# GpSimd's pack copies made to wait for VectorE's, row outputs kept in the step of their weighing, and x reloaded later in the last head

## The chip, the cores and the metric

The kernel runs on one core of a Trainium2 chip. Times are microseconds of device time of one execution; the measure is their median over the runs.

## What is computed

x is 2048 x 256, adj a 2048 x 2048 matrix of zeros and ones. The first layer is attention over eight heads, masked by the graph; the second is a graph convolution.

```
h = relu(layernorm(x));  A = max(adj, I)
q, k, v = h Wq[i], h Wk[i], h Wv[i]          (head i, 64 wide)
s = q k' / 8 + 0.01 I - 1e16 (1 - A)
x = x + sum_i softmax(s) v Wo[i]
h = relu(layernorm(x));  d = (adj.sum(1) + 1e-8) ** -0.5
out = x + ((d adj d) h) W' + b
```

Products run in fp16 with a high and a low part for each operand that needs it, so that an attention weight, once exponentiated, is split in two before it meets the values.

## The kernel before

The engines run five programs written out by hand, bound by semaphores. The attention is laid out on steps: 16 a head, 128 in all, and the last head's loop runs on to step 32 for the output projection. Each head's 2048 queries are worked in two ways. The second 1024 ("columns") are done transposed: TensorE (PE) makes scores (L1247 to L1249), ScalarE (ACT) takes the exponential (L708) and the high part (L712), the low part comes from GpSimd (POOL) in even steps (L592) and from VectorE (DVE) in odd ones (`low`, L1061), and two steps later PE weighs the values with both (`weigh`, L1270 to L1274). The first 1024 queries ("rows") come one tile of 128 every even step: PE makes its scores in two halves (L1174, L1178), DVE adds the mask and takes the maximum (`drain`, L888), ACT does the exponential and the high part (L636, L645) one and two steps later, POOL subtracts for the low part in step +3 in two halves (`row_low`, L555), SyncE (SP) transposes the high part by DMA in step +3 (L441) and the low part in step +4 (L447), and PE weighs the row in step +7 (`weigh_row`, L1214 to L1216). DVE's `keep_row` (L909, L911) takes the weighed row out of PSUM in step +8. The row's probabilities have two buffers: L888 of a half waits for POOL's L555 on the same half of two rows before. The low part has one buffer: L555 waits for the transpose of the row before.

In between, PE fills two auxiliary PSUM buffers in turn, and DVE drains them in the same order: two "row" jobs in each even step, two "max" jobs (L1163, drained by L871) in each odd one, and for the next head the projection of queries and keys in two halves of 1024 nodes, ("proj", h, 0) in step 0 and ("proj", h, 1) in step 3, the values in step 10 and two small "crow" jobs (L1184). A fill waits until the job two places before it has been drained.

A projection's half is drained into split_hi and split_lo (L850, L852) and copied from there into the packed operands: DVE's `pack` makes three copies of 64 x 1024 fp16 (L830 to L832) at the ends of steps 1 and 4, and POOL's `pack_second` three others (L567, L569, L572) in steps 2 and 4, behind its L592 of the same step. Neither waits for the other. The drain of the second half waits for both engines' copies of the first.

In each step DVE's order is: `keep_row`, the drain of the first job, `low`, the drain of the second, `evacuate` (the column block's output, L951 and L957, in steps 1 and 9), the drains that are left, `pack`. PE's `weigh` of a new column block (in steps 2 and 10) waits until every row weighed so far has been kept, since the two share PSUM banks.

In the last head SP also brings back, in steps 6, 8, 10 and 12, the four quarters of x that the residual of the output projection needs (L512, 512 KB each), and in steps 7 and 9 half of the other heads' outputs (L464, 896 KB each); the transposes of the rows share its queue. DVE waits for all four quarters of x once, ahead of the first residual in step 17.

Of the kernel before, what the change touches and what calls it, by code (L numbers as in the profile page):

```python
# [7 lines left out]
ROW_TILES = 8  # L8
STREAMED_ROWS = (2, 5, 7)
FIRST_COLS = 5  # L10
TO_EXP, TO_HI, TO_LOW, TO_TURN_HI, TO_TURN_LO, TO_WEIGH, TO_KEEP = 1, 2, 3, 3, 4, 7, 8
OUT_STEP = 16
STREAMS = 3
OUT_ORDER = (8, 9, 10, 11, 0, 1, 2, 3, 12, 13, 14, 15, 4, 5, 6, 7)
# [38 lines left out]
def adj_preln_kernel(nc, x, adj, Wks, Wqs, Wvs, Wo, W1, b1, out):  # L53
# [52 lines left out]
    def rows_at(g, stage):  # L106

        return [r for r in range(RT) if ROW_STEP[r] + stage == g]

    USES = sorted([(row_step(h, t, ST), "row", h, t) for h in range(H) for t in STREAMED]  # L110
                  + [(max_step(h, c, ST), "max", h, c) for h in range(H) for c in range(NCT)
# [15 lines left out]
    def out_index(s):  # L127

        return s - OUT_STEP if OUT_STEP <= s < OUT_STEP + NT else None
# [18 lines left out]
    with ctx:  # L148
# [6 lines left out]
        def sem(name):  # L155
            return ctx.enter_context(nc.semaphore(name))
# [46 lines left out]
        def half_done(h, i): return 4 + 6 * (h - 1) + 3 * i if h >= 1 else 2 * i  # L203
# [133 lines left out]
        head_stored = [sem(f"head_stored{i}") for i in range(NB)]  # L337
        heads_again = [sem(f"heads_again{i}") for i in range(2)]
        resident_stored = sem("resident_stored")
        x_again = sem("x_again")  # L340
        out_stored = sem("out_stored")
        consts = sem("consts")
        order_dve = sem("order_dve")
# [58 lines left out]
        def _(sp):  # L402
# [80 lines left out]
            for h in range(H):  # L483
                for s in range(ST if h < H - 1 else LAST_STEPS):
                    g = ST * h + s
                    if h == 0 and s < len(RESIDENT):
                        store_resident(s)
                    for r in rows_at(g, TO_TURN_LO):
                        turn_low(r)
                    for r in rows_at(g, TO_TURN_HI):  # L490
                        turn_high(r)
                    for n in loads_at(g):
                        load_mask(n)
                    if s == 15 and h < H - 1:
                        store_head(h, 0)
                    if s == 7 and h >= 1:
                        store_head(h - 1, 1)
                    if s == 10 and h < H - 1:
                        store_head(h, CB0)
                    if s == 2 and h >= 1:  # L500
                        store_head(h - 1, CB0 + 1)
                    if h == H - 2 and s == 8:
                        sp.wait_ge(aux_done, job("proj", H - 1, 1) + 1)
                        sp.dma_start(wo, Wo.rearrange("h k d -> (h k) d").rearrange("(c p) d -> p c d", p=P))\
                            .then_inc(late_loaded, 16)
                        sp.dma_start(w1_in, W1.rearrange("(t p) d -> p t d", p=P)).then_inc(late_loaded, 16)
                        sp.dma_start(bias, b1.rearrange("(a d) -> a d", a=1).to_broadcast([P, D]))\
                            .then_inc(late_loaded, 16)
                    if h == H - 1 and s in (6, 8, 10, 12):
                        part = slice((s - 6) // 2 * TB, (s - 4) // 2 * TB)  # L510
                        sp.wait_ge(scores_ready, (H - 1) * ST)
                        sp.dma_start(x2[:, part, :], x_rows[:, part, :]).then_inc(x_again, 16)  # L512
                    if h == H - 1 and s in (7, 9):
                        heads_back(kept_first, 0, (s - 7) // 2)
                    if h == H - 1 and s == 15:
                        sp.wait_ge(aux_done, ROWS_DONE)
                        sp.wait_ge(resident_stored, 16 * len(RESIDENT))
                    if h == H - 1 and s in (15, 17):
                        heads_back(kept_last, 1, (s - 15) // 2)
# [13 lines left out]
        def _(pool):  # L533
# [24 lines left out]
            def pack_second(h, i):  # L558

                par, cols = h % 2, slice(i * HALF, (i + 1) * HALF)  # L560
                pool.wait_ge(aux_done, job("proj", h, i) + 1)
                if h >= 1:
                    pool.wait_ge(lo_pool, lo_count(ST * (h - 1) + 2 + 2 * i))
                if i == 0 and h > 1:
                    pool.wait_ge(scores_ready, (h - 1) * ST)
                done = half_done(h, i)
                g_.tensor_copy(qB(par)[0:64, cols], split_hi[0:64, :]).then_inc(packs_half, 1)  # L567
                pool.wait_ge(packs_half, done + 1)
                g_.tensor_copy(kB(par)[0:64, cols], split_lo[64:128, :]).then_inc(packs_half, 1)  # L569
                pool.wait_ge(packs_half, done + 2)  # L570
                if h >= 1:
                    g_.tensor_copy(qA(par)[64:128, cols], split_lo[0:64, :]).then_inc(packs_half, 1)  # L572
                    pool.wait_ge(packs_half, done + 3)
# [162 lines left out]
        def _(dve):  # L736
# [162 lines left out]
            def keep_row(r):  # L899

                h, t = r // NR, r % NR
                bank, _ = row_bank(ROW_STEP[r] + TO_WEIGH)
                dve.wait_ge(row_weighed, r + 1)
                if 1 <= h < H - 1:
                    dve.wait_ge(head_stored[t // TB], 16 * h)
                if r == RT - NR // 2:
                    dve.wait_ge(resident_stored, 16 * len(RESIDENT))
                dst = head_out[:, t, :] if h < H - 1 else last_out(t, 1)[:, 0, :]
                link(v.reciprocal(row_rec[:, :], row_sum[:, t:t + 1]))  # L909
                settle()  # L910
                v.tensor_scalar(dst, acc_ps[:, bank, 0:KD], row_rec[:, 0:1], None, ALU.mult).then_inc(row_kept, 1)  # L911
# [151 lines left out]
            for h in range(H):  # L1063
                last = h == H - 1
                for s in range(LAST_STEPS if last else ST):
                    n = ST * h + s
                    jobs = JOBS_AT[n] if s < ST else []
                    for r in rows_at(n, TO_KEEP):
                        keep_row(r)
                    for one in jobs[0:1]:  # L1070
                        drain(*one)
                    if 1 <= s <= ST and not pool_step(s - 1):
                        low(n - 1)
                    elif s == 0 and h >= 1:
                        low(n - 1)
                    for one in jobs[1:2]:
                        drain(*one)
                    if LAG <= s < ST + LAG and (s - LAG) % MP == MP - 1:
                        dve.wait_ge(pv_done, n - LAG + 1)
                        evacuate(h, (s - LAG) // MP)  # L1080
                    if s == LAG - 1 and h >= 1:
                        dve.wait_ge(pv_done, h * ST)
                        evacuate(h - 1, NCB - 1)
                    for k in splits_at(s) if last else ():
                        split_heads(k)
                    if last and out_index(s - 1) is not None:
                        if out_index(s - 1) == 0:
                            dve.wait_ge(x_again, 64)
                        residual(out_index(s - 1))
                    for one in jobs[2:]:  # L1090
                        drain(*one)
                    if not last and s in PACK_AT:
                        pack(h + 1, *PACK_AT[s])
                    if last:
                        last_head(s)
# [19 lines left out]
        def _(pe):  # L1115
# [84 lines left out]

            def weigh_row(r):

                bank, col_block = row_bank(ROW_STEP[r] + TO_WEIGH)
                par = r // NR % 2
                pe.wait_ge(hi_turned[r % 2], 16 * (r // 2 + 1))
                for half in range(2):
                    pe.wait_ge(lo_turned[half][r % 2], 16 * (r // 2 + 1))
                if r >= 1:
                    pe.wait_ge(row_kept, r)
                if col_block >= 1:  # L1210
                    pe.wait_ge(acc_used, col_block)
                dst = acc_ps[:, bank, 0:KD]
                for t in range(NT):
                    m.matmul(dst, turned_hi(r)[:, t, :], values[:, par, t, KD:2 * KD], start=(t == 0), stop=False)  # L1214
                    m.matmul(dst, turned_hi(r)[:, t, :], values[:, par, t, 0:KD], start=False, stop=False)  # L1215
                    last = m.matmul(dst, turned_lo(r)[:, t, :], values[:, par, t, KD:2 * KD],  # L1216
                                    start=False, stop=(t == NT - 1))
                last.then_inc(row_weighed, 1)
                rows_weighed["n"] += 1
# [116 lines left out]
            for h in range(H):  # L1336
                last_one = h == H - 1
                for s in range(LAST_STEPS if last_one else ST):
# [5 lines left out]
                        fill(*one)  # L1344
                    if s < ST:
                        scores(h, s, 1)
                    for r in rows_at(n, TO_WEIGH):
                        weigh_row(r)
                    if last_one and out_index(s) is not None:
                        transpose_heads(out_index(s))  # L1350
# [80 lines left out]
```

## Time and profile before

| what | us |
|---|---|
| median of 3 runs | 849.17 |
| lowest and highest | 844.02, 850.32 |
| the profiled execution | 841.5 |
| its span | 839.8 |

The profiled execution took 1.7 us more than its span, which is what lies ahead of the first and behind the last instruction. A row of a timeline names start, duration, engine, line, what is written and read, how many instructions are merged, and in brackets the idle time before it and what ended it. The eight heads begin 80.6 to 82.4 us apart but for the first; what follows the attention takes the last 120 us.

### The profile page before, as it was taken

To read this page: it belongs to the slowest core of one execution; us is meant where nothing else is said; L and a number is where in the kernel's file an instruction comes from. 1 tells how busy PE (TensorE), PEld (TensorE's weight loads), DVE (VectorE), ACT (ScalarE), POOL (GpSimd) and SP (SyncE) were. 2 spreads that over 40 slices of the span, in tenths; PEclk is the share of its full clock that TensorE was granted. 3 is DMA by queue.
4 is the path that set the end of the run, shared out by engine and by line. 5 is a ranking of instruction groups with operands and counts; after the bars stand their busy time and mean duration, and the time that the engine had idled before them with its cause. 6 is when DMAs were issued, how large, how long until landed. Compare 5 with 4: busy or idle time off the path is not lost.

```text
span 839.8 us, 22584 instructions
## 1 busy us (share of the span) xinstructions
PE 734.7 (87%) x9486; PEld 471.8 (56%) x9572; DVE 651.5 (78%) x1212; ACT 593.6 (71%) x558; POOL 509.1 (61%) x275
## 2 busy tenths in 40 slices
PE   2568889988988999899989998999899988589898
PEld 2334456555655665566547655665566655566455
DVE  7897888888788888878887879887887877565702
ACT  5876678777876887678767976886788988444310
POOL 1101776678568766866687668667867878833200
PEclk9768999999999999999999999999999999899999
DMA  9997679999987899789979996998899999882002
GB/s 282 389 425 284 174 176 189 197 158 180 197 189 169 163 204 198 157 161 205 203 152 188 192 200 153 179 210 177 167 212 224 210 233 218 189 152 50 1 26 76
DMA packets 332197, 157.59 MB, mean 188 GB/s; under 512 B 308288, under 2 KB 317376, under 8 KB 330048
## 3 DMA queue, kind: packets, MB, share of 16 engines
q1 hardware_dynamic: 332096, 156.14, 85.4%
q8 instruction: 76, 1.25, 0.6%
q14 instruction: 25, 0.20, 0.1%
HBM read 70.65 MB, written 14.16 MB: 101 GB/s over the span
## 4 chain that ended last, share of the span: by engine, by line
PE 59%; DVE 15%; POOL 9%; issue 6%; DMA 5%; ACT 4%; SPq 2%; DVEq 0%; POOLq 0%; ACTq 0%
PE aux_ps L1163 5%; PE aux_ps L1144 5%; POOL work L555 5%; PE aux_ps L1174 5%; DMA work<-work 4%; DVE work L888 4%; PE scores_ps L1247 4%; PE scores_ps L1248 4%; PE aux_ps L1178 4%; PE aux_ps L1316 3%; PE acc_ps L1216 3%; PE acc_ps L1214 3%; PE acc_ps L1215 3%; PE scores_ps L1249 3%; PE acc_ps L1270 2%
## 5 line engine op out<-in xcount | busy, mean ns | idle before, releaser
L555 POOL TENSOR_TENSOR work<-work 128x1024 f16<-128x1024 f32 x128 | 272.0, 2145 | 30.6 <-DMA work<-work 28.9
L592 POOL TENSOR_TENSOR work<-work 128x1024 f16<-128x1024 f32 x64 | 154.4, 2412 | 134.8 <-ACT work L712 134.7
L708 ACT ACTIVATE work<-scores_ps 128x1024 f32<-128x1024 f32 x128 | 130.5, 1020 | 124.3 <-PE scores_ps L1249 113.2
L871 DVE CUSTOM_DVE_ANT_0 aux_ps<-aux_ps,masks 128x1024 f32<-128x1024 f32 x120 | 147.0, 1232 | 53.3 <-PE aux_ps L1163 52.9
L888 DVE CUSTOM_DVE_ANT_0 work<-aux_ps,masks 128x1024 f32<-128x1024 f32 x128 | 156.0, 1219 | 20.5 <-POOL work L555 12.1
L712 ACT ACTIVATE work<-work 128x1024 f16<-128x1024 f32 x128 | 135.3, 1057 | 11.6
L1270 PE MATMUL acc_ps<-values,work 128*128 128x65 f16 x1024 | 122.6, 195 | 14.3 <-DVE head_out L911 7.4
L636 ACT ACTIVATE work<-work,row_shift 128x2048 f32<-128x2048 f32 x64 | 127.2, 1987 | 0.0
L1274 PE MATMUL acc_ps<-values,work 128*128 128x65 f16 x1024 | 122.9, 197 | 0.0
L1272 PE MATMUL acc_ps<-values,work 128*128 128x64 f16 x1024 | 122.3, 194 | 0.0
L1270 PEld LDWEIGHTS acc_ps<-values,work 128*128 128x128 f16 x1024 | 98.4, 100 | 41.4 <-issue 13.6
L645 ACT ACTIVATE work<-work 128x2048 f16<-128x2048 f32 x64 | 121.2, 1894 | 0.0
L1174 PE MATMUL aux_ps<-packs 128*128 128x512 f16 x256 | 99.3, 388 | 20.8 <-DVE cmax L871 17.5
L1272 PEld LDWEIGHTS acc_ps<-values,work 128*128 128x128 f16 x1024 | 97.4, 98 | 21.7 <-issue 2.1
L1214 PE MATMUL acc_ps<-values,work 128*128 128x64 f16 x1024 | 100.5, 192 | 3.2 <-DVE masks L911 3.2
L1163 PE MATMUL aux_ps<-packs 128*128 128x512 f16 x256 | 79.9, 395 | 25.1 <-DVE row_max L888 10.9
L1214 PEld LDWEIGHTS acc_ps<-values,work 128*128 128x128 f16 x1024 | 94.6, 99 | 11.3 <-issue 4.2
L1216 PE MATMUL acc_ps<-values,work 128*128 128x64 f16 x1024 | 100.7, 194 | 0.0
L1215 PE MATMUL acc_ps<-values,work 128*128 128x64 f16 x1024 | 100.5, 193 | 0.0
L1178 PE MATMUL aux_ps<-packs 65*128 65x512 f16 x256 | 99.3, 388 | 0.0
L1247 PE MATMUL scores_ps<-packs 128*128 128x512 f16 x256 | 98.0, 383 | 1.4 <-ACT mask_T L629 0.8
L1248 PE MATMUL scores_ps<-packs 65*128 65x512 f16 x256 | 98.4, 384 | 0.0
(168 smaller groups left out, 1438.1 us busy)
## 6 DMA issues: line engine op xcount, KB each, us to landing
masks<-mask_rows SPq DMA_DIRECT2D x83, 512.0 KB, 4.3
work<-in_adj_dram SPq DMA_DIRECT2D x16, 1024.0 KB, 8.6
mask_rows<-packs SPq DMA_DIRECT2D x8, 512.0 KB, 6.8
mask_rows<-masks SPq DMA_DIRECT2D x8, 512.0 KB, 5.8
heads_kept<-head_out SPq DMA_DIRECT2D x28, 128.0 KB, 4.2
work<-work SPq DMA_TRANSPOSE x192, 4.3
work<-in_x_dram SPq DMA_DIRECT2D x4, 512.0 KB, 5.4
packs<-in_x_dram SPq DMA_DIRECT2D x4, 512.0 KB, 4.5
```

What stands on the lines that cost most here:

```text
L555: g_.tensor_tensor(row_lo_sb[:, cols], row_prob(r)[:, cols], row_hi_sb(r)[:, cols], ALU.subtract).then_inc(row_lo, 1)
L592: g_.tensor_tensor(prob_lo(n), prob(s), prob_hi(n), ALU.subtract).then_inc(lo_pool, 1)
L712: a.activation(prob_hi(n), prob(s), ACT.Copy).then_inc(hi_done, 1)
L871: v.tensor_tensor_reduce(out=aux_flat(n), in0=aux_flat(n), in1=rows[:, half * HALF:(half + 1) * HALF], scale=1.0, scalar=-3e38, op0=ALU.ad ...
L888: v.tensor_tensor_reduce(out=row_prob(r)[:, cols], in0=aux_flat(n), in1=mask_rows("row", h, t)[:, cols], scale=1.0, scalar=-3e38, op0=ALU. ...
L1174: m.matmul(ps[:, c, :], qA(par)[:, q:q + P], kA(par)[:, k0:k0 + QB], start=True, stop=False)
L1178: last = m.matmul(ps[:, c, :], qB(par)[0:65, q:q + P], kB(par)[0:65, k0:k0 + QB], start=False, stop=True)
L1214: m.matmul(dst, turned_hi(r)[:, t, :], values[:, par, t, KD:2 * KD], start=(t == 0), stop=False)
L1247: m.matmul(dst, kA(par)[:, k], qA(par)[:, q], start=True, stop=False)
L1248: m.matmul(dst, kB(par)[0:65, k], qB(par)[0:65, q], start=False, stop=False)
L1270: m.matmul(acc(b)[:, u, 0:KD + 1], prob_hi(n)[:, cols], values[:, par, t, KD:VW], start=(t == 0 and u == 0), stop=False, skip_group_check= ...
L1272: m.matmul(acc(b)[:, u, 0:KD], prob_hi(n)[:, cols], values[:, par, t, 0:KD], start=False, stop=False, skip_group_check=True)
```

## The change

Three edits. `pack_second` waits, for every head but the first, until DVE's `pack` of the same half is done (packs_ready). Rows weighed in a step of a head but the last are kept in the same step, behind `evacuate` and ahead of the drains that are left and of `pack`; those weighed in the last head are kept at the start of the next step, as all were before. And the quarters of x are loaded in steps 12, 14, 16 and 18 of the last head, in the order in which the output projection goes through them (GROUPS: 2, 0, 3, 1), each with its own semaphore, for which DVE waits ahead of the quarter's first residual. The table LATER is empty.

```diff
-TO_EXP, ..., TO_WEIGH, TO_KEEP = 1, 2, 3, 3, 4, 7, 8
+TO_EXP, ..., TO_WEIGH = 1, 2, 3, 3, 4, 7
...
+    LATER = {}
+    def weigh_step(r):
+        return ROW_STEP[r] + TO_WEIGH + LATER.get(r, 0)
+    def weighed_at(g):
+        return [r for r in range(RT) if weigh_step(r) == g]
+    def kept_at(g):
+        return [r for r in range(RT) if weigh_step(r) + (weigh_step(r) >= ST * (H - 1)) == g]
...
-                    if h == H - 1 and s in (6, 8, 10, 12):
-                        part = slice((s - 6) // 2 * TB, (s - 4) // 2 * TB)
+                    if h == H - 1 and s in (12, 14, 16, 18):
+                        b = GROUPS[(s - 12) // 2]
                         sp.wait_ge(scores_ready, (H - 1) * ST)
-                        sp.dma_start(x2[:, part, :], x_rows[:, part, :]).then_inc(x_again, 16)
+                        sp.dma_start(x2[:, b * TB:(b + 1) * TB, :], x_rows[:, b * TB:(b + 1) * TB, :])\
+                            .then_inc(x_again[b], 16)
...
                 if i == 0 and h > 1:
                     pool.wait_ge(scores_ready, (h - 1) * ST)
+                if h >= 1:
+                    pool.wait_ge(packs_ready, 2 * h + i + 1)
                 done = half_done(h, i)
...
-                    for r in rows_at(n, TO_KEEP):
+                    for r in kept_at(n) if last else ():
                         keep_row(r)
...
                         evacuate(h - 1, NCB - 1)
+                    for r in kept_at(n) if not last else ():
+                        keep_row(r)
...
-                        if out_index(s - 1) == 0:
-                            dve.wait_ge(x_again, 64)
+                        if out_index(s - 1) % TB == 0:
+                            dve.wait_ge(x_again[GROUPS[out_index(s - 1) // TB]], 16)
                         residual(out_index(s - 1))
...
-                    for r in rows_at(n, TO_WEIGH):
+                    for r in weighed_at(n):
                         weigh_row(r)
```

## Rows read from the trace of the kernel before

**Rows 1.** Busy time of the engines on the page: time, share, instructions.

```profile
PE 734.7 (87%) x9486; PEld 471.8 (56%) x9572; DVE 651.5 (78%) x1212; ACT 593.6 (71%) x558; POOL 509.1 (61%) x275
```

**Rows 2.** Waits of the whole run: who for whom, total us, times, longest.

```profile
POOL work L555 <- DMA work<-work: 28.9, 25, 3.4
PE aux_ps L1174 <- DVE cmax L871: 17.5, 7, 3.0
PE acc_ps L1270 <- DVE head_out L911: 7.4, 6, 1.4
```

**Rows 3.** Timeline of VectorE in head 1, steps 1 to 6.

```profile
168.26 0.42 DVE L832 COPY packs<-split_hi 64x1024 f16<-64x1024 f16 x1
168.72 0.16 DVE L909 RECIPROCAL row_rec<-row_sum 128x1 f32<-128x1 f32 x1
...
179.36 1.22 DVE L852 SCALAR_TENSOR_TENSOR split_lo<-aux_ps,split_hi 128x1024 f16<-128x1024 f32 x1
180.50 0.15 DVE L909 RECIPROCAL row_rec<-row_sum 128x1 f32<-128x1 f32 x1
...
182.03 1.22 DVE L1061 TENSOR_TENSOR work<-work 128x1024 f16<-128x1024 f32 x1
...
184.62 0.92 DVE L830 COPY packs<-split_hi 64x1024 f16<-64x1024 f16 x1
...
186.73 1.17 DVE L832 COPY packs<-split_hi 64x1024 f16<-64x1024 f16 x1
187.94 1.23 DVE L871 CUSTOM_DVE_ANT_0 aux_ps<-aux_ps,masks 128x1024 f32<-128x1024 f32 x1
...
191.15 1.23 DVE L888 CUSTOM_DVE_ANT_0 work<-aux_ps,masks 128x1024 f32<-128x1024 f32 x1 [0.15 <-POOL work L555]
...
192.30 1.88 DVE L1061 TENSOR_TENSOR work<-work 128x1024 f16<-128x1024 f32 x1
```

**Rows 4.** Timeline of GpSimd in the same steps of head 1.

```profile
173.59 1.03 POOL L567 COPY packs<-split_hi 64x1024 f16<-64x1024 f16 x1
...
176.91 4.22 POOL L555 TENSOR_TENSOR work<-work 128x1024 f16<-128x1024 f32 x2
182.58 2.67 POOL L592 TENSOR_TENSOR work<-work 128x1024 f16<-128x1024 f32 x1 [1.46 <-ACT work L712]
185.39 1.05 POOL L567 COPY packs<-split_hi 64x1024 f16<-64x1024 f16 x1
...
188.88 4.22 POOL L555 TENSOR_TENSOR work<-work 128x1024 f16<-128x1024 f32 x2
```

**Rows 5.** Timeline of TensorE, head 1, steps 2, 6 and 7.

```profile
169.35 0.19 PE L1270 MATMUL acc_ps<-values,work 128*128 128x65 f16 x1 [1.20 <-DVE head_out L911]
...
189.28 0.39 PE L1174 MATMUL aux_ps<-packs 128*128 128x512 f16 x1 [2.42 <-DVE cmax L871]
...
192.57 0.38 PE L1184 MATMUL aux_ps<-id,c 128*1 128x128 f16 x4
...
195.38 0.39 PE L1163 MATMUL aux_ps<-packs 128*128 128x512 f16 x1 [1.66 <-DVE row_max L888]
```

**Rows 6.** Timeline of head 0, step 6, VectorE.

```profile
110.10 1.23 DVE L888 CUSTOM_DVE_ANT_0 work<-aux_ps,masks 128x1024 f32<-128x1024 f32 x1 [0.54 <-POOL work L555]
```

**Rows 7.** Windows by engine, head 3, step 7: length, busy us, clock, DMA share.

```profile
358.40:361.80 3.40, 3.40 (x34) 2.12 (x33) 2.00 (x3) 1.20 (x2) 3.40 (x3) 0.50 0.57 158
```

**Rows 8.** Timelines of SyncE, GpSimd and TensorE, last head, steps 8 to 13.

```profile
686.05 0.59 SPq L512 DMA_DIRECT2D packs<-in_x_dram  x1
...
687.31 4.22 POOL L555 TENSOR_TENSOR work<-work 128x1024 f16<-128x1024 f32 x2 [3.40 <-DMA work<-work]
...
697.67 2.13 POOL L555 TENSOR_TENSOR work<-work 128x1024 f16<-128x1024 f32 x1 [3.07 <-DMA work<-work]
...
692.66 0.20 PE L1270 MATMUL acc_ps<-values,work 128*128 128x65 f16 x1 [2.60 <-DVE work L1061]
...
703.04 0.20 PE L1270 MATMUL acc_ps<-values,work 128*128 128x65 f16 x1 [1.25 <-DVE work L1061]
```

More of the change, by code:

```diff
@@ L10 @@
 FIRST_COLS = 5
-TO_EXP, TO_HI, TO_LOW, TO_TURN_HI, TO_TURN_LO, TO_WEIGH, TO_KEEP = 1, 2, 3, 3, 4, 7, 8
+TO_EXP, TO_HI, TO_LOW, TO_TURN_HI, TO_TURN_LO, TO_WEIGH = 1, 2, 3, 3, 4, 7
 OUT_STEP = 16
@@ L339, in adj_preln_kernel @@
         resident_stored = sem("resident_stored")
-        x_again = sem("x_again")
+        x_again = [sem(f"x_again{b}") for b in range(NB)]
         out_stored = sem("out_stored")
@@ L901, in keep_row @@
                 h, t = r // NR, r % NR
-                bank, _ = row_bank(ROW_STEP[r] + TO_WEIGH)
+                bank, _ = row_bank(weigh_step(r))
                 dve.wait_ge(row_weighed, r + 1)
@@ L1201, in weigh_row @@
             def weigh_row(r):
-                bank, col_block = row_bank(ROW_STEP[r] + TO_WEIGH)
+                bank, col_block = row_bank(weigh_step(r))
                 par = r // NR % 2
```

## The prediction, made before the changed kernel was built

> **What bounds the kernel now.** I began with busy time: TensorE works 87% of the span and no other engine over 78% [rows 1], so a saving counts only where it ends an idle stretch of PE. The waits of the whole run come next. In the steady part of the heads two waits of PE name VectorE: seven waits before the row scores L1174 for the drain L871, 17.5 us in all, and six before the column weighing L1270 for `keep_row`, 7.4 us [rows 2]. GpSimd's row_low waits 28.9 us for DMA in 25 places, which hurts only where somebody then waits for GpSimd [rows 2]. The timelines of head 1 show the places: 1.20 us at step 2, 2.42 us at step 6, and 1.66 us at step 7, where PE waits for the drain L888 [rows 5]. The other heads repeat the first two within 0.6 us (7.4 / 6 = 1.23; 17.5 / 7 = 2.5). So both waits at which the change aims are real. The question is what is late next.
>
> **Part 1, the collision of copies (step 4, heads 0 to 6).** A DVE copy with GpSimd idle takes 0.42 us. In step 4 the three take 0.92, 1.17 and 1.17 (first and last in [rows 3]), from 184.62 to 187.90: 2.0 us more than three at 0.42. GpSimd's copies take 3.32 us from start to the next instruction without DVE's beside them (173.59 to 176.91) and 3.49 with them (185.39 to 188.88) [rows 4]. The starts read as taking turns: each instruction waits for the end of the other engine's. That holds for more than copies. DVE's `low` takes 1.22 us at 182.03, but 1.88 at 192.30, where it begins beside the end of GpSimd's L555 (188.88 + 4.22 = 193.10) and ends 1.08 after it [rows 3, 4]; GpSimd's L592, begun beside `low` at 182.58, takes 2.67, against some 2.1 for a half of L555 of the same size, and ends 2.0 after `low` (183.25) [rows 3, 4]. The Trainium skill, SBUF — State Buffer, section "Who interferes with whom", has the rule: VectorE and GpSimd share a pair of ports, and for an instruction of VectorE that needs both its ports, or reads two inputs in SBUF, whoever starts first holds it to the end. The trace agrees. By that rule alone the edit looks good; what speaks against it is the queue behind the wait.
>
> Behind `pack_second` on GpSimd stand L555 of step 5 and L592 of step 6; DVE's L888 of step 6 needs that L555's first half. In head 1 it started at 191.15 after 0.15 us of waiting for it [rows 3], just when the half ended (188.88 + 4.22 / 2 = 190.99) [rows 4]. GpSimd is as late as DVE here, so ending DVE's delay alone gives PE nothing beyond step 6.
>
> **Part 2, keep_row.** It costs DVE about 0.4 us (168.72 to the next instruction) wherever it stands. The order changes only in steps 1 and 3 of heads 1 to 6; elsewhere nothing stands between its old place and the new. In step 1 it now comes ahead of three copies, 1.3 us, so PE's 1.20 us at step 2 goes [rows 5]. PE stays 1.2 us ahead until step 4, since from step 3 on DVE and ACT wait for PE there. In step 3 keep_row falls into DVE's wait for the projection, so the drain L888 of step 4, now behind it, gains 0.4 us more.
>
> **The two together, head 1, on before's clock.** I work with the turns above.
> - DVE: L852 at 179.36 - 1.2 = 178.16; L888 follows 1.14 later, at 179.30; `low` at 180.44. GpSimd's L555 runs until 176.91 + 4.22 = 181.13, and nothing has moved it. So `low` ends 1.08 after that, at 182.2, where it would have taken 1.22. The first copy came 1.37 after `low` ended (184.62 against 183.25), so it stands at 183.57.
> - GpSimd: L592 waits for ACT, which follows PE: 182.58 - 1.2 = 181.38. It waits for `low` and ends 2.0 after it, at 184.2 [rows 4]. DVE's first copy waits for that, as it did before (182.58 + 2.67 = 185.25, copy ended at 185.54), and ends at 184.5; the others end at 185.35.
> - GpSimd's copies now start at 185.45, before 185.39. Undisturbed, they take 3.32: L555 at 188.77, before 188.88. Its half ends at 190.9, L888 starts at 191.04 instead of 191.15, and PE's max fill of step 7 comes 0.1 us sooner than 195.38 [rows 5].
>
> So DVE finishes its copies 2.5 us earlier and PE gets 0.1. Part 1 costs GpSimd 1.2 us of idling, and part 2 pays it. PE's wait at step 6 becomes one of 1.1 us there, and 2.3 us before the small fill L1184 (which needs L888 and stays near 192.3, [rows 5]) and 1.8 us at step 7. Six heads: 6 x 0.1 = 0.6 us less. The other bound: `low` at 180.44 is not held, then 0.65 less per head, 4 us in all.
>
> In head 0 there is no row to keep, so nothing pays. The pattern of copies is that of head 1, and DVE already waited 0.54 us for L555 [rows 6]. GpSimd's copies start when DVE's end: the first copy starts 0.77 before GpSimd's, takes 0.92, the others 0.86 together, plus 0.1: 1.1 later, less 0.17 of collision. I take +0.9 us.
>
> For the first halves (step 2) DVE's copies ended at 168.68, long before GpSimd's at 173.59 [rows 3, 4]: the wait costs nothing.
>
> **Part 3, x.** In the last head the loop over GpSimd and the transposes is the limit: L555 waits 3.40 and 3.07 us for the low part's transposes, and PE, behind `low` and L888, 2.60 and 1.25 [rows 8]. The quarters at steps 6, 8 and 10 stand between transposes, each holding SP for 0.6 us (686.05 to 686.74 for one) and loading the DMA engines. The fourth, at step 12, is there before and after. Lower bound of the gain: nothing, if the transposes are limited by their own time. By issue alone, 3 x 0.69 = 2.1 us. Upper bound: PE's idle time here, 2.60 + 1.25 = 3.9. I take 2.4, near the issue. The new places cost little: in step 14 the load stands ahead of one transpose of high parts, needed only three steps later; in steps 16 and 18 SP has waits to fill. Each quarter is there long before its first residual: four steps of the queue lie between. If that cover were gone, the price is one landing, under 5 us.
>
> **The clock.** PE's idle time of one head around steps 6 and 7 was 2.42 + 1.66 = 4.1 us [rows 5]; after, by the sum above, 1.1 + 2.3 + 1.8 = 5.2, with little work in between and nearer to step 7, from which on PE has no slack. In head 3 the stretch right behind the wait of step 7 was granted 0.50, the lower level of 1.2 GHz [rows 7]: 3.4 us, 1.7 us of work lost. Before, I find one head that paid this in full. After, I expect more, since the idle time now ends where the critical work begins: about three more heads at half of it or all, +3 us. Bounds: -1.7 (none) to 6 x 1.7 = +10. The Trainium skill, TensorE: Matmul & The Clock Gate, section "What's actually happening", says that an idle array falls to half rate; no sum here hangs on it.
>
> **The sum.** +0.9 - 0.6 - 2.4 + 3 = +0.9, against the profiled 841.5. The median of the runs, 849.17, is 7.7 above that execution; I add the change to the median: 850 us.
>
> **The rivals.**
> - VectorE's delay was the true bound, and GpSimd's L555 comes earlier than I reckon. For it: the waits name DVE, 17.5 us. Against: the 0.15 and 0.54 us of L888 waiting for L555. In full it gives 7 x 2.5 = 17.5 less, plus x: 849 - 20 = 829; at half, 839. Chance 0.16, for both.
> - The clock decides (the other sign). If PE, idle in steps 6 and 7, is granted half rate in every head's step 7, that is 6 heads more x 1.7 = 10, with the other terms +8 or more: 858. It decides once five heads pay in full. Chance 0.15.
> - The x edit does nothing, the transposes keeping their own pace: 849 + 3.3 = 852.5. Chance 0.12.
> - The forecast: DVE's wait goes and GpSimd's takes its place. Chance 0.57; its own range is 843 to 856.
>
> Chances: faster by over 1% (8.5 us, about what a measurement can tell from no change) 0.15: the first rival where it is more than half true. Slower by over 1% 0.13. Same 0.72. The range leaves out half of the first rival and the end of the second: 840 to 859.
>
> **What would show it.** After: copies L830 to L832 at 0.42 but for the first, 0.9, in step 4. No PE wait for L911 at step 2. The waits of L1174 for L871 fall from 2.4 to about 1 us, and new ones appear before L1184. L888 of step 6 waits more than 2 us for L555, seven times: this row decides. The distance from head to head stays at 80.5 to 82.5 us. In the last head L555's waits for DMA fall to 1 to 2 us. I am wrong if the heads stand 79 us apart or less, if L888 does not wait for L555, or if half-rate stretches fall on step 7 in most heads.

## The result, and the profile after

| | kernel before | changed kernel |
|---|---|---|
| median, us | 847.88 | 857.89 |
| lowest and highest | 844.02, 850.32 | 856.63, 858.92 |
| span of the profiled execution | 839.8 | 857.2 |

Each column has four runs. The ratio is 1.0122, 95% interval [1.0077, 1.0166]: the change costs 10 us. The forecast of no change to 1% missed it; the range (840 to 859) held it, near its upper end. The two profiled executions lie further apart, 17.4 us, since that of the kernel before is one of its fast ones.

The change moves the lines of the program. What was L888 (drain of a row) is now L905, L871 (drain of a max) is L888, L555 is L570, L592 is L609, L1061 is L1078, the copies L830 to L832 are L847 to L849 and GpSimd's are L584, L586, L589; the fills L1174, L1184 and L1163 are L1193, L1203 and L1182; `keep_row` ends in L928. In the kernels of the experiments the same lines stand up to three further up.

The waits of the whole run in the changed kernel, to be set beside [rows 2]:

```profile
DVE work L905 <- POOL work L570: 27.6, 14, 3.4
...
PE aux_ps L1203 <- DVE row_max L905: 16.5, 8, 2.3
PE aux_ps L1182 <- DVE row_max L905: 14.9, 15, 1.8
...
POOL packs L584 <- DVE packs L849: 9.2, 7, 1.3
...
PE aux_ps L1193 <- DVE cmax L888: 6.2, 7, 1.3
```

PE's seven waits before the row fill have shrunk from 17.5 to 6.2 us, and the six for `keep_row` in the steady heads, 7.4 us, are gone. In their place stand eight of 16.5 us before the small crow fill, and GpSimd's seven for VectorE's copies, 1.3 us each.

Head 1 on the three engines: VectorE, GpSimd, TensorE. Compare [rows 3 to 5].

```profile
188.18 0.92 DVE L847 COPY packs<-split_hi 64x1024 f16<-64x1024 f16 x1
189.12 0.42 DVE L848 COPY packs<-split_hi 64x1024 f16<-64x1024 f16 x1
189.55 0.42 DVE L849 COPY packs<-split_hi 64x1024 f16<-64x1024 f16 x1
190.01 1.23 DVE L888 CUSTOM_DVE_ANT_0 aux_ps<-aux_ps,masks 128x1024 f32<-128x1024 f32 x1
...
195.71 1.23 DVE L905 CUSTOM_DVE_ANT_0 work<-aux_ps,masks 128x1024 f32<-128x1024 f32 x1 [2.64 <-POOL work L570]
```

```profile
186.01 2.81 POOL L609 TENSOR_TENSOR work<-work 128x1024 f16<-128x1024 f32 x1 [0.27 <-ACT work L729]
190.13 1.03 POOL L584 COPY packs<-split_hi 64x1024 f16<-64x1024 f16 x1 [1.31 <-DVE packs L849]
...
193.44 4.22 POOL L570 TENSOR_TENSOR work<-work 128x1024 f16<-128x1024 f32 x2
```

```profile
191.35 0.39 PE L1193 MATMUL aux_ps<-packs 128*128 128x512 f16 x1 [0.81 <-DVE cmax L888]
...
197.00 0.37 PE L1203 MATMUL aux_ps<-id,c 128*1 128x128 f16 x2 [2.28 <-DVE row_max L905]
...
199.94 0.61 PE L1182 MATMUL aux_ps<-packs 128*128 128x512 f16 x1 [0.96 <-DVE row_max L905]
```

VectorE is through its copies 1.79 us after the first starts (3.28 before), and then idles 2.64 us until the half of L570 is there. From the first copy to that drain it is 195.71 - 188.18 = 7.53 us; before it was 6.53 [rows 3].

The granted clock, by windows (length; busy us of PE, PEld, DVE, ACT, POOL; clock; DMA share; GB/s), around that place in head 1 and at the same place in head 2:

```profile
193.00:196.40 3.40, 1.72 (x29) 1.11 (x27) 0.76 (x2) 3.16 (x3) 3.32 (x3) 1.00 0.64 177
196.40:199.80 3.40, 1.98 (x7) 0.57 (x7) 3.40 (x4) 0.72 (x1) 3.40 (x2) 0.51 0.71 133
199.80:203.20 3.40, 3.26 (x27) 1.89 (x28) 2.23 (x6) 0.91 (x1) 3.40 (x3) 0.50 0.63 175
```

```profile
281.80:285.20 3.40, 1.72 (x6) 0.56 (x5) 3.11 (x6) 0.00 (x0) 3.40 (x2) 0.50 0.79 160
285.20:288.60 3.40, 3.40 (x53) 2.85 (x52) 1.00 (x2) 2.34 (x3) 3.40 (x2) 0.50 0.22 86
```

PE is busy for 1.72 of 3.4 us, then it is granted 0.50 (1.2 GHz) for 6.8 us. The first half of this overlaps a wait; the second, where PE is busy 3.26 and 3.40 of 3.4 us, is work at half speed behind the last wait of step 7. The trace shows such a stretch in each of the seven heads 0 to 6. From ScalarE's first high part of one head (L712, now L729) to that of the next it is 85.1, 83.9, 82.7, 82.4, 83.3, 83.1, 83.0 us, against 81.7, 82.3, 80.6, 82.4, 80.6, 80.6, 81.7 before.

The kernel before has stretches of half clock near this place too, of 3.4 us, in five of the seven heads (0, 2, 3, 5, 6), but heads 2 and 5 take 80.6 us with one, as head 4 does without. In head 2 it falls between two waits of PE, and in head 3 behind the second of them. PE's fills of steps 6 and 7 in head 2 (half clock 273.0 to 276.5), and that of step 7 in head 3 (358.4 to 361.8):

```profile
271.55 0.39 PE L1174 MATMUL aux_ps<-packs 128*128 128x512 f16 x1 [2.42 <-DVE cmax L871]
...
277.64 0.60 PE L1163 MATMUL aux_ps<-packs 128*128 128x512 f16 x2
...
358.24 0.95 PE L1163 MATMUL aux_ps<-packs 128*128 128x512 f16 x2 [1.66 <-DVE row_max L888]
```

In head 2 the slower work only uses up the wait of step 7, which is gone; head 3 keeps the wait and pays behind it: 82.4 us. Head 1 is as long (82.3) at full clock: there L888 waits 1.1 us more for L555, which had waited for a transpose. So not every 2 us between heads is the clock.

Of the 17.4 us between the two profiled executions, 13.6 lie in heads 0 to 6, 1.2 ahead of them, and 2.6 behind the start of the last head. In windows, from the start of the last head to the first transpose of the output projection, and from there to the end:

```profile
655.60:731.70 76.10, 66.06 (x1028) 43.60 (x1024) 65.27 (x101) 69.90 (x63) 61.23 (x28) 0.98 1.10 207
731.70:857.20 125.50, 111.26 (x832) 73.37 (x832) 61.42 (x157) 33.11 (x45) 32.02 (x21) 0.93 0.38 86
```

Before, the two were 79.6 and 119.5 us: 3.5 us are won and 6.0 are lost, and the clock of the second part is 0.93 where it was 0.97.

### The profile page after: what moved, and what is told of

It is laid out like the page before. It is cut to its first block, busy times and chain, and to the rows that moved or that the text cites. A ratio compares the mean times of both kernels' runs of the same rounds, so it can differ in the third digit from the quotient of the medians.

```text
span 857.2 us, 22678 instructions
## 1 busy us (share of the span) xinstructions
PE 755.8 (88%) x9572; PEld 479.8 (56%) x9572; DVE 650.2 (76%) x1212; ACT 592.7 (69%) x558; POOL 512.4 (60%) x275
## 4 chain that ended last, share of the span: by engine, by line
PE 41%; DVE 16%; POOL 15%; DMA 11%; issue 8%; SPq 4%; ACT 4%; POOLq 0%; DVEq 0%; ACTq 0%
POOL work L570 8%; DMA work<-work 8%; DVE work L905 6%; PE aux_ps L1182 4%; PE aux_ps L1335 3%; PE scores_ps L1268 3%; POOL work L609 3%; PE scores_ps L1267 3%; PE scores_ps L1266 3%; PE acc_ps L1235 2%; PE acc_ps L1233 2%; PE acc_ps L1234 2%; PE aux_ps L1171 2%; PE aux_ps L1197 2%; PE aux_ps L1193 2%
## 5 line engine op out<-in xcount | busy, mean ns | idle before, releaser
L570 POOL TENSOR_TENSOR work<-work 128x1024 f16<-128x1024 f32 x128 | 271.6, 2141 | 28.0 <-DMA work<-work 26.6
L609 POOL TENSOR_TENSOR work<-work 128x1024 f16<-128x1024 f32 x64 | 158.6, 2478 | 138.5 <-ACT work L729 138.4
L888 DVE CUSTOM_DVE_ANT_0 aux_ps<-aux_ps,masks 128x1024 f32<-128x1024 f32 x120 | 146.8, 1234 | 57.3 <-PE aux_ps L1182 57.0
L905 DVE CUSTOM_DVE_ANT_0 work<-aux_ps,masks 128x1024 f32<-128x1024 f32 x128 | 156.0, 1219 | 35.0 <-POOL work L570 27.6
L729 ACT ACTIVATE work<-work 128x1024 f16<-128x1024 f32 x128 | 135.3, 1057 | 11.6
L1289 PE MATMUL acc_ps<-values,work 128*128 128x65 f16 x1024 | 120.6, 193 | 5.7 <-DVE work L1078 3.5
L1293 PE MATMUL acc_ps<-values,work 128*128 128x65 f16 x1024 | 121.1, 196 | 0.0
L1291 PE MATMUL acc_ps<-values,work 128*128 128x64 f16 x1024 | 120.4, 193 | 0.0
L1289 PEld LDWEIGHTS acc_ps<-values,work 128*128 128x128 f16 x1024 | 97.4, 99 | 30.8 <-issue 4.9
L1233 PE MATMUL acc_ps<-values,work 128*128 128x64 f16 x1024 | 107.4, 197 | 5.9 <-DVE masks L928 5.2
L1291 PEld LDWEIGHTS acc_ps<-values,work 128*128 128x128 f16 x1024 | 96.2, 97 | 20.6
L1233 PEld LDWEIGHTS acc_ps<-values,work 128*128 128x128 f16 x1024 | 98.8, 102 | 15.2 <-issue 8.8
L1235 PE MATMUL acc_ps<-values,work 128*128 128x64 f16 x1024 | 107.3, 199 | 0.0
L1234 PE MATMUL acc_ps<-values,work 128*128 128x64 f16 x1024 | 107.2, 198 | 0.0
L1182 PE MATMUL aux_ps<-packs 128*128 128x512 f16 x256 | 81.6, 402 | 28.5 <-DVE row_max L905 14.9
L1234 PEld LDWEIGHTS acc_ps<-values,work 128*128 128x128 f16 x1024 | 98.2, 100 | 8.3 <-issue 1.9
L1193 PE MATMUL aux_ps<-packs 128*128 128x512 f16 x256 | 97.0, 379 | 6.3 <-DVE cmax L888 6.2
L1267 PE MATMUL scores_ps<-packs 65*128 65x512 f16 x256 | 100.3, 392 | 0.0
```

The costliest lines, as they stand in the source:

```text
L570: g_.tensor_tensor(row_lo_sb[:, cols], row_prob(r)[:, cols], row_hi_sb(r)[:, cols], ALU.subtract).then_inc(row_lo, 1)
L609: g_.tensor_tensor(prob_lo(n), prob(s), prob_hi(n), ALU.subtract).then_inc(lo_pool, 1)
L729: a.activation(prob_hi(n), prob(s), ACT.Copy).then_inc(hi_done, 1)
L888: v.tensor_tensor_reduce(out=aux_flat(n), in0=aux_flat(n), in1=rows[:, half * HALF:(half + 1) * HALF], scale=1.0, scalar=-3e38, op0=ALU.ad ...
L905: v.tensor_tensor_reduce(out=row_prob(r)[:, cols], in0=aux_flat(n), in1=mask_rows("row", h, t)[:, cols], scale=1.0, scalar=-3e38, op0=ALU. ...
L1267: m.matmul(dst, kB(par)[0:65, k], qB(par)[0:65, q], start=False, stop=False)
```

## The experiments

The theories as they stood after the result. A, queue and clock: `keep_row` and the wait cancel in GpSimd's queue, and the loss comes from the idle time, which lies closer together and brings the half clock onto step 7. B, queue alone, the clock incidental. C, the reload of x makes the loss. Each ratio below is against the kernel before in the same job; medians of two changed kernels are compared only where they ran in one job.

**The wait alone.** The added wait, on the kernel before:

```diff
+                if h >= 1:
+                    pool.wait_ge(packs_ready, 2 * h + i + 1)
```

> Only GpSimd's wait for packs_ready is added to the kernel before. Theory A (queue and clock): GpSimd's copies of the second half start when VectorE's end, 1.1 us later in each of seven heads, with nothing to pay for it, so L555 and the drain L888 of step 6 are 0.9 to 1.1 us later per head (+7 us), and TensorE's idle time in steps 6 and 7 brings a half-rate stretch onto step 7 in most heads (+1.7 us each, about five more than before): +14 to +18 us, about 863 us. Theory B (the clock is incidental, only the queue counts): +7 us, 855 us. Theory C (the loss is that of x's reload): no change, 848 us.

864.0 against 846.48 us, ratio 1.0211 [1.0169, 1.0254]: +17.5 us, theory A's number and not B's. VectorE in head 1:

```profile
186.74 0.92 DVE L846 COPY packs<-split_hi 64x1024 f16<-64x1024 f16 x1
...
194.26 1.22 DVE L904 CUSTOM_DVE_ANT_0 work<-aux_ps,masks 128x1024 f32<-128x1024 f32 x1 [2.64 <-POOL work L569]
```

7.52 us from one to the other, 1.0 more than before. Seven heads of that make 7 us, so some 10 are left, which the queue does not explain.

**keep_row alone.** The wait and x's new places taken out of the changed kernel.

```diff
-                if h >= 1:
-                    pool.wait_ge(packs_ready, 2 * h + i + 1)
```

> Only keep_row is moved into the step of the weighing. Theories A and B: without the wait the 1.2 us that TensorE gains at step 2 reach GpSimd, whose copies start about 1.1 us sooner and still take turns with VectorE's; L888 of step 6 follows about 1 us sooner in six heads: -6 to -8 us, about 841 us. If instead VectorE's copies, colliding, hold the chain where it was, 847 us.

841.16 against 846.48 us, ratio 0.9937 [0.9901, 0.9973]: -5.3 us. VectorE and then GpSimd in head 1:

```profile
183.48 0.92 DVE L844 COPY packs<-split_hi 64x1024 f16<-64x1024 f16 x1
...
190.01 1.23 DVE L902 CUSTOM_DVE_ANT_0 work<-aux_ps,masks 128x1024 f32<-128x1024 f32 x1 [0.15 <-POOL work L569]
```

```profile
184.25 1.05 POOL L581 COPY packs<-split_hi 64x1024 f16<-64x1024 f16 x1
```

The distance is 6.53 us, as before, and both ends came 1.14 us sooner (184.62 and 191.15 in [rows 3]). So the 1.2 us that PE gains at step 2 do reach step 7, when nothing holds GpSimd. Its copies start 0.77 us after VectorE's first, and collide with them: the collisions stay, and the time falls.

**x alone.** Only SP's loads and VectorE's waits for them, as in the change's diff.

> Only x's quarters are moved to steps 12, 14, 16 and 18. Theory A: the loop of steps 7 to 13 runs about 3 us faster, but the loads in steps 14 and 16 stand ahead of the last rows' transposes and give it back: -1 to +3 us, about 849 us. Theory C (this edit makes the loss): +8 to +10 us, 857 us.

842.67 against 846.48 us, ratio 0.9959 [0.9935, 0.9984]: -3.8 us. It gains by more than theory A had, and C falls. Windows of the profiled execution: in the kernel before from the start of the last head to the first transpose of the output projection, and from there to the end; then the same two of this kernel.

```profile
640.70:720.30 79.60, 67.01 (x1023) 44.59 (x1027) 63.00 (x103) 70.09 (x63) 61.90 (x28) 0.96 1.10 225
720.30:839.80 119.50, 106.50 (x823) 70.77 (x832) 56.48 (x154) 33.05 (x44) 30.77 (x21) 0.97 0.33 72
```

```profile
640.80:718.80 78.00, 65.69 (x1023) 43.69 (x1027) 66.13 (x103) 70.03 (x63) 61.16 (x28) 0.98 1.10 211
718.80:840.00 121.20, 107.94 (x823) 71.11 (x832) 56.46 (x154) 33.03 (x44) 30.73 (x21) 0.96 0.36 84
```

Before the transposes 1.6 us are won, behind them 1.7 are lost, and the spans are 839.8 and 840.0. So the gain of the medians is real by its interval, but where it arises is not shown: these two executions don't differ.

**The wait and keep_row, x as before.**

```diff
-                    if h == H - 1 and s in (12, 14, 16, 18):
+                    if h == H - 1 and s in (6, 8, 10, 12):
```

> The whole change but x, which is reloaded in steps 6 to 12 as before. Theory A: the heads stand 82.4 to 83.9 us apart as in the changed kernel, so +6 to +10 us against before, about 856 us, half-rate stretches at step 7 of every head. Theory C: 848 us.

859.61 against 846.48 us, ratio 1.0132 [1.0066, 1.0197]. The loss is whole without x: C is out a second time. What x adds beside the wait is not shown either: this interval holds the changed kernel's ratio.

**The change without the wait.**

```diff
-                if h >= 1:
-                    pool.wait_ge(packs_ready, 2 * h + i + 1)
```

> The changed kernel without GpSimd's wait: keep_row moved and x in steps 12, 14, 16, 18. If the wait, through the idle time that it leaves TensorE, makes the whole loss, this is the sum of the two single edits: -5.3 and -3.8 us against before, 837 us, heads of 79.5 to 80 us apart where the clock stays. If keep_row or x lose by being together, 846 us or more. Against x in steps 19 to 21 it tells what the places 14 and 16 cost: 1 to 2 us, or nothing.

838.7 against 846.23 us, ratio 0.9894 [0.9860, 0.9928]: -7.5 us, near the sum of the single edits, -9.1. The wait turns a gain of 7.5 us into a loss of 10.

**Filling one idle stretch.** In the changed kernel nine matmuls ahead of the crow fill of step 6.

```diff
+                    if s == 6 and not last_one:
+                        pe.wait_ge(exp_done, n + 1)
+                        for _ in range(9):
+                            m.matmul(scores_ps[:, 0, :], kA(h % 2)[:, 0:P], qA(h % 2)[:, 0:QB], start=True, stop=True)
```

> The changed kernel, and TensorE issues nine more matmuls of 128 x 512 in step 6 of heads 0 to 6, ahead of the crow fill L1184, into scores_ps, which is free there and is overwritten by step 7's scores; 9 x 0.22 = 1.9 us of the 2.28 us that it waits there. Theory A (the half-rate stretches cost time of their own): the stretches of 6.8 us around step 7 vanish, each head is 1.5 to 1.8 us shorter, -11 to -12 us against the changed kernel, about 846 us. Theory B (GpSimd's queue alone sets the heads, the clock is incidental): no change, 858 us, with the stretches gone.

856.74 us, ratio 1.0121 [1.0058, 1.0183]: the changed kernel's time. The profiled execution took 847.92 with half-rate stretches left in two steady heads; the other three took 855.55 to 859.32. One answer for each theory. The filling left 2.02 us of idling before the max fill. The mean clocks of the other three, 0.966, 0.962 and 0.958, are those of the kernel before (0.961 in its profile), and yet they take some 10 us longer; no trace of them shows where the half clock fell. This run settles nothing, and theory A owes an explanation for it.

**Filling all of it**, beside the changed kernel again.

```diff
+            def spin(h, count):
+                for _ in range(count):
+                    m.matmul(scores_ps[:, 0, :], kA(h % 2)[:, 0:P], qA(h % 2)[:, 0:QB], start=True, stop=True)
...
+                        spin(h, 4)      # ahead of scores(h, 6, 0)
...
+                        spin(h, 9)      # ahead of the crow fill
...
+                        spin(h, 8)      # behind it
```

> The changed kernel with all three idle stretches of TensorE in steps 6 and 7 filled by matmuls of 128 x 512 into scores_ps: 4 ahead of the first scores of step 6, 9 ahead of the crow fill, 8 behind it (21 x 0.215 = 4.5 us a head, in 0.8 + 2.3 + 1.7 us of idling), heads 0 to 6. The first filling left 2.0 us idle at one place, and its runs outside the profile stayed where the changed kernel's are. Theory A (half-rate stretches cost the heads time of their own): no half-rate stretch in steps 6 to 8 in any execution, heads of 80.5 to 81.5 us, 10 to 12 us below the changed kernel in the same job. Theory B (the clock is incidental): the same time as the changed kernel, within 3 us.

> The changed kernel once more, beside the filled one on the same chip: 1.010 to 1.014 of the kernel before, heads of 82.4 to 84 us, half-rate stretches of 6.8 us at step 7.

845.47 us, ratio 1.0012 [0.9980, 1.0044], against 857.47 us and 1.0136 [1.0080, 1.0192] for the changed kernel in the same job. Matmuls whose result nobody reads, 4.5 us of them a head, make the kernel 12.0 us faster. PE's waits for L905 before the crow fill fall from 16.7 us in all to 2.0, and GpSimd's queue is as late as it was. Waits of the filled kernel:

```profile
DVE work L905 <- POOL work L570: 28.8, 16, 3.0
...
PE aux_ps L1203 <- DVE row_max L905: 2.0, 6, 0.3
```

Windows around step 7: two of head 3 of the filled kernel, then two of head 4 of the changed one.

```profile
360.00:363.40 3.40, 3.32 (x16) 1.33 (x15) 3.33 (x6) 0.00 (x0) 3.40 (x3) 1.00 0.78 147
363.40:366.80 3.40, 3.40 (x79) 2.76 (x78) 1.92 (x3) 3.07 (x3) 3.40 (x2) 1.00 0.43 140
```

```profile
445.20:448.60 3.40, 1.98 (x7) 0.57 (x7) 3.37 (x5) 0.60 (x1) 3.40 (x2) 0.50 0.75 140
448.60:452.00 3.40, 3.38 (x29) 2.00 (x30) 2.15 (x4) 1.03 (x1) 3.40 (x3) 0.50 0.62 168
```

Between 97.2 us and the last head no window of the filled kernel is at half clock. Its heads take 83.7, 80.7, 81.6, 83.6, 80.6, 80.6, 81.5 us, 11.2 less in all than the changed kernel's. The shortest, 80.6, is the shortest of the steady heads before, where the changed kernel has 82.4. Head 3 takes 83.6 at full clock, and in it GpSimd waits 3.9 us for transposes, against 0.8 in head 4: that is a delay of another kind, as in head 1 of the kernel before. B is out: 12 us of the loss go when the gaps are filled, and to within a few us the queue terms cancel.

**x out of the way.** Without the wait, x's last three quarters behind the last row's transposes.

```diff
-                    if h == H - 1 and s in (12, 14, 16, 18):
-                        b = GROUPS[(s - 12) // 2]
+                    if h == H - 1 and s in (12, 19, 20, 21):
+                        b = GROUPS[(12, 19, 20, 21).index(s)]
```

> keep_row moved, no wait, and x's quarters in steps 12, 19, 20 and 21. If the loads in steps 14 and 16 stood before the last rows' transposes, then with them out of the way the last head keeps the 2 to 3 us gained in steps 6 to 12 and pays nothing later: keep alone 841.2 less 4 to 6 us, about 836 us, and the distance from the first output transpose to the end is that of the kernel before, 119.5 us, not 125. If x's places don't matter, 838 us as the sum of the two single edits.

835.65 against 845.79 us, ratio 0.9873 [0.9825, 0.9921]: the fastest kernel here. Against the one with x in steps 14 to 18 (0.9894, another job) the intervals overlap, so what the later places add is not shown. The tail did not come back to 119.5 us: in the profile it was 122.8.

**The same, with its idle time filled** (10 matmuls ahead of step 6's scores, 7 behind the crow fill).

> keep_row moved, x in steps 12, 19, 20, 21, no wait, and the two idle stretches of step 6 and 7 filled: 10 matmuls ahead of step 6's scores (2.15 of 2.52 us), 7 behind the crow fill (1.5 of 1.66 us). Theory A: heads of 79.6 us in every execution, none of 80.7 or 82.3 as the unfilled one had: 2 to 4 us below the 835.7 us of the unfilled, a narrower spread of its runs. Theory B: 835.7 us.

838.14 us, ratio 0.9912 [0.9880, 0.9945]. Theory A's bonus of 2 to 4 us is not there. In the unfilled kernel (0.9873) the stretches of half clock are 3.4 us, one in each of six heads, and five of them begin ahead of the wait of step 7, where PE has slack. Heads 3 and 5 take 79.7 and 79.6 us with one, head 2 takes 79.6 without, and so does the shortest filled head. Removing them buys nothing that these runs show: the clock costs only where it outlasts the wait.

This run also prices the wait with the clock out of the way. The changed kernel with its gaps filled, run beside it, took 845.47 us, 7.3 more. Apart from the places of x and four filling matmuls a head the two differ by the wait: 1.0 us for each of seven heads, as VectorE's rows of the first experiment had it (7.52 against 6.53).

**L555 of step 5 ahead of the copies.** From here on, changes to the kernel with x late. GpSimd's copies of the second half go to step 5 behind `row_low`, and the wait for packs_ready goes ahead of it.

```diff
-                    if h < H - 1 and s in (2, 4):
+                    if h < H - 1 and s in (2, 5):
                         pack_second(h + 1, s // 2 - 1)
...
+                    if h < H - 1 and s == 5:
+                        pool.wait_ge(packs_ready, 2 * h + 4)
                     for r in rows_at(n, TO_LOW):
                         row_low(r)
```

> As the run with x late, but GpSimd makes its copies of the second half in step 5 behind L555, and waits for packs_ready ahead of that L555. Theory A: L555's halves of step 5 now come about 3 us sooner than in the changed kernel, L888 of step 6 waits for nothing, the copies of VectorE take 1.8 us in all and those of GpSimd end at about 193 (head 1 of before), before the max fill of step 7 needs them: TensorE's idle time of steps 6 and 7 falls to 2 to 3 us, heads of 77 to 78.5 us against 79.5 to 82, so 10 to 15 us below the run with x late. If GpSimd's queue was not what held step 7, no gain.

840.84 us, ratio 0.9954 [0.9925, 0.9982], 5 us slower than the base (835.65), where 10 to 15 faster was expected. The wait moved once more. TensorE, head 1, step 7:

```profile
193.00 0.38 PE L1182 MATMUL aux_ps<-packs 128*128 128x512 f16 x1 [2.79 <-POOL packs L587]
```

The max fill of step 7 reads what GpSimd's last copy writes, and waits for it 2.8 us in each of seven heads. I had set that copy's end against PE's old arrival, not its new one.

**The same without any wait.**

```diff
-                    if h < H - 1 and s == 5:
-                        pool.wait_ge(packs_ready, 2 * h + 4)
```

> As the run before it, without any wait for packs_ready. L555 of step 5 starts at once behind L592 and collides with VectorE's copies: each of two copies waits for a half of 2.1 us. By the rule of turns VectorE's copies end at about 189.3 instead of 185.4 (head 1), so TensorE waits for the drain L871 again, by 3 to 4 us in step 6, and most of the gain is lost: 4 to 10 us slower than with the wait. If the collisions were harmless, the same time.

853.47 us, ratio 1.0096 [1.0070, 1.0123], 12.6 us slower than with the wait, a little beyond the expected 10. VectorE in head 1:

```profile
186.66 0.92 DVE L845 COPY packs<-split_hi 64x1024 f16<-64x1024 f16 x1
187.60 2.27 DVE L846 COPY packs<-split_hi 64x1024 f16<-64x1024 f16 x1
189.88 2.25 DVE L847 COPY packs<-split_hi 64x1024 f16<-64x1024 f16 x1
```

and GpSimd beside it:

```profile
187.25 4.59 POOL L570 TENSOR_TENSOR work<-work 128x1024 f16<-128x1024 f32 x2
```

A copy of 0.42 us takes 2.27 where a half of `row_low` (2.1 us) stands in its way: the turns again. What a collision costs here is about the length of the other engine's instruction.

## Why the prediction was right in its range and wrong in its likeliest case

**Part 1, the copies: right.** The three take 0.92, 0.42, 0.42, as forecast. GpSimd's queue took over as the limit: L905 of step 6 waits 2.64 us for L570 (over 2 was asked, and this was named as the row that decides), and head 0 waits too. The price of the wait in GpSimd's queue was put at 0.9 us in head 0; the wait alone shows 1.0 in head 1. The lines of head 1 came as worked out: with the 4.6 us by which this head starts later (its first high part at 163.10, before 158.50), the forecast has VectorE's first copy at 188.17, the end of the copies at 189.95, L570 at 193.37 and L905 at 195.64. The trace has 188.18, 189.97, 193.44 and 195.71.

**Part 2, keep_row: right, in place and size.** PE's wait at step 2 is gone. That its 1.2 us pay for the wait's is borne out from both sides: -5.3 us alone (1.14 us a head in the trace), and 80.6 us in the shortest heads when both are there and the idle time is filled. The sum without the clock was forecast at +0.9 - 0.6 - 2.4 = -2.1 us; by the runs it is 7.3 - 5.3 - 3.8 = -1.8. The filled kernel itself came out at +0.0 us with an interval of -1.7 to +3.7, so the agreement is one of a few us. VectorE's `low` was held by GpSimd, as reckoned: 1.72 us instead of 1.22 with keep_row alone.

**The idle stretches of PE: right.** Forecast 1.1, 2.3 and 1.8 us; measured 0.81, 2.28 and 0.96. The last is smaller because PE came to it later: from the crow fill to that wait it took 1.98 us (197.00 to 198.98), part of it at half rate, against 1.15 before.

**Part 3, x: right in sign and size by the medians, the rest open.** Forecast -2.4 us, measured -3.8 alone. In the traces the part before the output projection is 1.6 us shorter with x alone and 3.5 in the changed kernel, but the part behind is longer by 1.7 and 6.0. GpSimd's waits for the transposes did not fall to 1 to 2 us: two of 2.63 and 2.67 are left. "The new places cost little" was not so in this trace. SP's queue in the last head after the change, steps 14 to 16:

```profile
724.09 2.08 SPq L526 DMA_DIRECT2D packs<-in_x_dram  x1
726.27 3.50 SPq L455 DMA_TRANSPOSE work<-work  x1
729.88 0.56 SPq L478 DMA_DIRECT2D masks<-heads_kept  x1
730.49 5.31 SPq L461 DMA_TRANSPOSE work<-work  x2
```

One load held SP for 2.08 us, not 0.6 (the other three here, and all four with x alone, took 0.58 or 0.59), and the low part's transposes started at 730.49, when `row_low` of step 15 had just ended. Before, the first of them started two us after that `row_low` began. What waited then, GpSimd and TensorE:

```profile
737.07 2.13 POOL L570 TENSOR_TENSOR work<-work 128x1024 f16<-128x1024 f32 x1 [0.87 <-DMA work<-work]
```

```profile
744.54 0.21 PE L1233 MATMUL acc_ps<-values,work 128*128 128x64 f16 x1 [3.98 <-DVE masks L928]
```

Before, PE's longest wait at that line was 2.02 us. How much of the 6.0 us comes from the load and how much from the clock (0.93) is not shown.

**The clock: the step that failed, by its size.** "About three more heads at half of it or all, +3 us" was the term. Filling the gaps takes off 12.0 us in all, and as one head (head 3) had paid before and takes 82.4 us in both kernels, about 10 came on top: the end of the bounds that I had given, and three times the term. The mechanism and the place were right, and so was the reason ("the idle time now ends where the critical work begins"). The price of a head was right as well: 12.0 us over seven heads is 1.7 each. What failed is the count. I took a chance for each head, but the idle time is the same in every head, and the trace shows them all hit. The prediction's own signs said so: half-rate stretches on step 7 in most heads, by which I called myself wrong, came, and the steady heads stand 82.4 to 83.9 us apart, not 80.5 to 82.5. The rival of the other sign, 858 us with a chance of 0.15, was that mechanism, and it gave the time: all heads paying, the queue terms as forecast. The range held the result because its upper end was drawn with this rival in view; the 850 us were missed.

"I find one head that paid this in full" was a right reading, but it left out the four other heads of the kernel before in which a stretch of half clock fell nearby, and at least two of which paid nothing. The stretches were there in most heads already; whether one costs depended on whether it fell ahead of the wait of step 7 (273.0 to 276.5 in head 2) or behind it (358.4 to 361.8 in head 3).

The Trainium skill, TensorE: Matmul & The Clock Gate, section "What's actually happening", says that an idle array falls to half rate. The trace agrees in part only: the clock fell behind a stretch in which PE was busy 1.72 of 3.4 us, and within a wait of 2.28 us, so the array had been half idle and not idle. The Trainium skill, SBUF — State Buffer, section "Who interferes with whom", says that whoever starts first holds the shared ports for the whole instruction. The trace agrees: 2.27 us for a copy of 0.42 beside a 2.1 us instruction. That the collision is real did not make its removal worth anything.

What stays open: why three runs of the kernel with one stretch filled were slow at a mean clock of 0.958 to 0.966; where x's gain arises; and why the tail stays at 122 to 123 us with x out of the way.

## What to carry to other kernels

Before a collision is cured by a wait, follow the queue behind the waiting engine: here two engines were equally late, and holding one to spare the other moved the wait without shortening the path. Idle time of TensorE has a second price where it is dense and ends just ahead of work without slack, and matmuls that nobody reads can measure it: if filling all the gaps makes the kernel faster, the loss was clock. Filling one of three told nothing here. Whether a stretch of half clock costs is read from the distance between heads with one and without.

## What the runs showed that I had not expected

A wait of 1.3 us, placed seven times, cost 17.5 us (the wait alone), 7 in the queue and about 10 that the queue does not explain. Adding 21 matmuls a head, 4.5 us of PE work, took 12 us off. And such fillings took nothing off a kernel whose stretches of half clock fell on a wait, so that a mean granted clock says little by itself: 0.961 went with 835.9 us in one kernel and with 841.5 in another, and 0.962 with 857.92 in a third. In the traces that were kept, the place of the stretch decides.
